# Turned products and row sums from column tiles of TensorE in the second attention

## The edit

In the second attention `mix` now takes the values (128 x 32, one head) as the stationary operand and the turned weights as the moving one. Each head's product comes out turned and lands in its own 32 partitions of PSUM; a second product with a 128 x 32 tile of ones gives the row sums, repeated over the same 32 partitions. ScalarE's exponentials no longer add up rows. VectorE takes the reciprocal of the repeated sums (128 x 256, twice a step) and multiplies (128 x 256, twice a step). TensorE turns the four graphs of the quotient back (`turn_back`) into the bank of the projections, from where ScalarE's exponential and VectorE's ELU read. The sums for the scores are made turned in the same manner, so that one turn (`turn_parts`) and its copy go; GpSimd splits them in four operations in place of five. The moments of the rows are written to `X` directly, and the addition of EPS goes from GpSimd to VectorE. The orders within a step are rearranged.

```diff
                 def summands(t, j):
                     for g in range(QG):
-                        mm = pe.matmul(T_[:, g * 2 * H:(g + 1) * 2 * H], xnT[(j - 1) % 2][:, g * P:(g + 1) * P],
-                                       wa[:, :], start=True, stop=True)
+                        mm = pe.matmul(T_[g * n:(g + 1) * n, 0:P], wa[:, :], xnT[(j - 1) % 2][:, g * P:(g + 1) * P],
+                                       start=True, stop=True)
...
-                def turn_parts(t, j):
...
                 def mix(t, j, u0):
...
-                            c = slice(u * P + i * hs, u * P + (i + 1) * hs)
-                        mm = pe.matmul(O_[ph % 2][:, c], p_i, hsb[ph][:, c], start=True, stop=True)
+                    else:
+                        for part in range(2):
+                            at = slice((2 * part + u % 2) * P, (2 * part + u % 2 + 1) * P)
+                            for i in range(4):
+                                c = slice(u * P + i * hs, u * P + (i + 1) * hs)
+                                mm = pe.matmul(O_[u // 2][i * hs:(i + 1) * hs, at],
+                                               ones_col[:, :] if part else hsb[ph][:, c],
+                                               pT[k][:, i * P:(i + 1) * P], start=True, stop=True)
                     mm.then_inc(o_done, 1)
+
+                def turn_back(t):
+                    q = t - 5
+                    pe.wait_ge(h_copied, NQ + min(t - 1, NQ))
+                    pe.wait_ge(hp_done, NQ + 2 * (q + 1))
+                    for g in range(QG):
+                        mm = pe.transpose(H_[:, g * P:(g + 1) * P], hp[q % 2][:, g * P:(g + 1) * P], ident[:, :])
+                    mm.then_inc(turned_back, 1)
...
                             ins = act.activation(ps[k][:, i * P:(i + 1) * P], es[k][:, i * P:(i + 1) * P], ACT.Exp,
                                                  bias=negm[ph if l == 0 else u][:, i:i + 1],
-                                                 accum_out=rowsum[ph][:, 4 * u + i:4 * u + i + 1])
+                                                 accum_out=None if l else rowsum[ph][:, i:i + 1])
...
+                def exp_turned(t):
+                        q = t - 5
+                        act.wait_ge(turned_back, q + 1)
+                        act.activation(ex[q % 2][:, :], H_[:, :], ACT.Exp, bias=minus_one[:, :]).then_inc(ex_done, 1)
...
+                def add_eps(t):
+                    var = moment(groups, P + 1, P + 2)
+                    dve.tensor_scalar(var, var, EPS, None, ALU.add).then_inc(eps_added, 1)
...
+                def divide(t, half):
+                    q = t - 4
+                    n = NQ + 2 * q + half + 1
+                    dve.wait_ge(o_done, NQ + q * QG + 2 * (half + 1))
+                    dve.reciprocal(inverse[:, :], O_[half][:, 2 * P:4 * P]).then_inc(rinv_done, 1)
+                    dve.wait_ge(rinv_done, n)
+                    dve.tensor_tensor(hp[q % 2][:, 2 * half * P:2 * (half + 1) * P], O_[half][:, 0:2 * P], inverse[:, :],
+                                      ALU.mult).then_inc(hp_done, 1)
...
-                    dve.scalar_tensor_tensor(mn[k][:, :], ex[k][:, :], 1.0, hp[k][:, :], ALU.min,
+                    dve.scalar_tensor_tensor(mn[k][:, :], ex[k][:, :], 1.0, H_[:, :] if l else hp[k][:, :], ALU.min,
                                              ALU.max).then_inc(elu_done, 1)
```

More of the change, by code:

```diff
@@ L104, in two @@
             return [sb(f"{name}{k}", shape, dt) for k in range(2)]
-        mv = [sb(f"mv{k}", [P, 2, QG, 2]) for k in range(RQ)]
         st = [sb(f"st{k}", [P, 2, QG, 6]) for k in range(RQ)]
-        neghalf = sb("neghalf", [P, 2 * QG])
+        neghalf = sb("neghalf", [P, 2, QG])
         minus_one = sb("minus_one", [P, 1])
@@ L113, in build_program @@
         hsb = [sb(f"hsb{k}", [P, QG * P]) for k in range(4)]
-        sums = two("sums", [P, QG, 2 * HEADS[1]])
-        rest = [sb(f"rest{k}", [P, QG, 2 * HEADS[1]]) for k in range(2)]
-        parts = two("parts", [P, QG, P // QG], BF16)
+        sumsT = two("sumsT", [P, P])
+        high = sb("high", [P, P], BF16)
+        low = sb("low", [P, P])
+        middle = sb("middle", [P, P], BF16)
         partsT = two("partsT", [P, P], BF16)
+        not_first, third = sb("not_first", [P, 1]), sb("third", [P, 1])
         pick_i = sb("pick_i", [P, QG, HEADS[1], P], BF16)
@@ L126, in build_program @@
         pT = two("pT", [P, 4 * P])
-        rowsum = [sb(f"rowsum{k}", [P, QG * max(HEADS)]) for k in range(4)]
-        rinv = sb("rinv", [P, QG * max(HEADS)])
+        rowsum = [sb(f"rowsum{k}", [P, QG]) for k in range(4)]
+        rinv = sb("rinv", [P, QG])
+        ones_col = sb("ones_col", [P, P // HEADS[1]])
+        inverse = sb("inverse", [P, 2 * P])
         hp = two("hp", [P, QG * P])
@@ L263, in xcols, with moment, of_step @@
             return X[:, bass.ds(q * QG, QG), lo:hi]
+        def moment(groups, lo, hi):
+            first, last = groups[0], groups[-1]
+            rows = X[:, QG * first:QG * last + QG, lo:hi].rearrange("p (q g) m -> p q g m", g=QG)
+            return rows[:, ::max(last - first, 1), :, :].rearrange("p q g m -> p q (g m)")
+        def of_step(l, t):
+            return [q for q in (t - 5 - l, t + 1) if 0 <= q < NQ]
         def graph(q, g, lo, hi):
@@ L369, in _ @@
             pool.memset(le[:, :, 0:1], 1.0)
-            pool.memset(neghalf[:, :], -0.5)
+            pool.memset(neghalf[:, :, :], -0.5)
             pool.memset(minus_one[:, :], -1.0)
             pool.memset(pc[:, :], 0.0)
-            for k in range(2):
-                pool.memset(parts[k][:, :, :], 0.0)
             pool.iota(tile_no[:, :], [[P, 2]], base=0, channel_multiplier=1, allow_small_or_imprecise_dtypes=True)
@@ L391, in pool_held, with deviations, scale_rows @@
                     pool.sem_inc(absorbed, 1)
-            def deviations(l, t, lo, hi):
+            def deviations(l, t):
                 n = l * MOMENTS + t + 2
-                var = mv[t % RQ][:, lo:hi, :, 1].rearrange("p n g -> p (n g)")
-                pool.wait_ge(moments, n)
-                pool.tensor_scalar(var, var, EPS, None, ALU.add).then_inc(eps_added, 1)
+                groups = of_step(l, t)
+                var = moment(groups, P + 1, P + 2)
                 pool.wait_ge(eps_added, n)
-                pool.tensor_tensor(var, var, neghalf[:, 0:(hi - lo) * QG], ALU.pow).then_inc(rstd, 1)
+                pool.tensor_tensor(var, var, neghalf[:, 0:len(groups), :], ALU.pow).then_inc(rstd, 1)
                 pool.wait_ge(rstd, n)
-            def scale_rows(q, m):
+            def scale_rows(q):
                 n = NQ + q + 1
                 wait(pool, xT_done, n - 2)
-                pool.tensor_tensor(xn[q % 2][:, :, :], X[:, QG * q:QG * q + QG, 0:P], each(m[:, :, 1], P),
+                rows = X[:, QG * q:QG * q + QG, :]
+                pool.tensor_tensor(xn[q % 2][:, :, :], rows[:, :, 0:P], each(rows[:, :, P + 1], P),
                                    ALU.mult).then_inc(xn_ready, 1)
@@ L417, in split_sums @@
             def split_sums(q):
+                s = sumsT[q % 2]
                 pool.wait_ge(sums_copied, q + 1)
[L420 to L430, removed]
+                pool.tensor_scalar(high[:, :], s[:, :], not_first[:, :], None, ALU.mult).then_inc(split, 1)
+                pool.wait_ge(split, q * SPLIT_LINKS + 1)
+                pool.tensor_tensor(low[:, :], s[:, :], high[:, :], ALU.subtract).then_inc(split, 1)
+                pool.wait_ge(split, q * SPLIT_LINKS + 2)
+                pool.tensor_scalar(middle[:, :], low[:, :], third[:, :], None, ALU.mult).then_inc(split, 1)
+                pool.wait_ge(split, q * SPLIT_LINKS + 3)
+                if q > 1:
+                    pool.wait_ge(s_done, NQ + (q - 1) * QG)
+                pool.tensor_tensor(partsT[q % 2][:, :], low[:, :], middle[:, :], ALU.subtract).then_inc(split, 1)
             for l in range(2):
                 for t in range(-1, NQ + 8 + 2 * l):
-                    first, second = t + 1 < NQ, 0 <= t - 5 - l < NQ
-                    if l and second:
+                    if l and 0 <= t - 6 < NQ:
                         add_elu(t - 6)
@@ L439, in _ @@
                     if l and 0 <= t < NQ:
[L440 to L446, removed]
+                        scale_rows(t)
+                    if of_step(l, t):
+                        deviations(l, t)
                     b, part = divmod(t - 8 - 2 * l, BQ)
@@ L524, in project @@
                     pe.wait_ge(xT_copied, G + 1)
+                    if l and there(t, 5, NQ):
+                        pe.wait_ge(elu_done, NQ + t - 4)
                     for g in range(QG):
@@ L591, in mix @@
                         pe.wait_ge(h_copied, G + 1)
-                        wait(pe, hp_done, G - 1)
+                        if l == 0:
+                            wait(pe, hp_done, G - 1)
+                    if l and u % 2 == 0 and q:
```

(150 more changed lines are left out.)

65 lines of the change are left out of this document (28 added, 37 removed).

## What the kernel has to compute

```python
def _L1_gnn_ref(x, adj, W, a):          # x: 128 x 128 x 128, W: 4 x 128 x 32
    Wh = einsum('bnf,hfd->bhnd', x, W)
    e = ei[:, :, :, None] + ej[:, :, None, :]      # ei, ej: products of Wh with a
    e = where(e > 0, e, 0.2 * e)
    e = where(adj > 0, e, -9e15)
    att = softmax(e, axis=-1)
    h = einsum('bhij,bhjd->bhid', att, Wh)
    return elu(h.transpose(0, 2, 1, 3).reshape(B, N, 128))

x = x + _L1_gnn_ref(_layernorm(x), adj, ...)
x = x + _L1_ffn_ref(_layernorm(x), ...)
```

## Baseline

| what | before |
|---|---|
| time, median of 3 runs | 1446.24 us |
| the profiled execution: its time | 1451.59 us |
| the profiled execution: its span | 1449.8 us |
| TensorE matmul (PE) busy | 1270.0 us (88%) |
| VectorE (DVE) busy | 1211.1 us (84%) |
| ScalarE (ACT) busy | 1014.4 us (70%) |
| GpSimd (POOL) busy | 865.7 us (60%) |
| mean granted TensorE clock | 0.915 of full speed |

### Profiler output for the unedited kernel

The page is one execution under the profiler, slowest core; times in us unless marked ns, Lnnn a source line. Parts: engine busy times, 40 slices in busy tenths (PEclk is TensorE's granted clock), DMA queues, the critical chain, the costliest instruction groups (busy, mean ns, idle before and its releaser), DMA issues. The chain is left out here.

```text
span 1449.8 us, 38157 instructions
## 1 busy us (share of the span) xinstructions
PE 1270.0 (88%) x10450; PEld 1183.1 (82%) x10450; DVE 1211.1 (84%) x4768; ACT 1014.4 (70%) x3638; POOL 865.7 (60%) x1040
## 2 busy tenths in 40 slices
PE   5898888617999999969999999999984499999998
PEld 4787877517999999967888888988873499999997
DVE  2899989749999999955789899899885499999997
ACT  3877777405666666638989899899881266666665
POOL 2378887775555555553447777677656455555554
PEclk9999999758999999978999999889995699999999
DMA  7811111111222222247000000000000122222221
GB/s 193 174 36 34 35 35 33 37 49 39 72 69 68 68 74 67 63 112 205 1 7 19 24 22 20 22 24 16 24 24 30 48 66 65 73 70 70 67 70 35
DMA packets 114126, 82.08 MB, mean 57 GB/s; under 512 B 22952, under 2 KB 105404, under 8 KB 113921
## 3 DMA queue, kind: packets, MB, share of 16 engines
q1 hardware_dynamic: 95808, 45.38, 13.2%
q0 software_dynamic: 18112, 34.27, 7.1%
HBM read 43.44 MB, written 39.66 MB: 57 GB/s over the span
## 5 line engine op out<-in xcount | busy, mean ns | idle before, releaser
L853 ACT ACTIVATE hh<-bank,wst 128x128 f32<-128x128 f32 x1240 | 354.8, 369 | 184.2 <-PE bank L701 184.2
L701 PE MATMUL bank<-xsT,wst 128*128 128x128 f32 x2480 | 331.1, 277 | 0.0
L713 PE MATMUL bank<-experts,hh 128*128 x2480 | 329.1, 276 | 1.1 <-ACT hh L853 1.1
L452 POOL DMA_INDIRECT rows_by_pair<-X,idx_rows x256 | 257.1, 1004 | 97.3 <-issue 90.2
L701 PEld LDWEIGHTS bank<-xsT,wst 128*128 128x128 f32 x2480 | 304.7, 194 | 0.0
L713 PEld LDWEIGHTS bank<-experts,hh 128*128 128x128 f32 x2480 | 303.4, 193 | 1.5 <-issue 1.5
L769 ACT ACTIVATE ps<-es,negm 128x128 f32<-128x128 f32 x640 | 251.0, 414 | 18.0 <-DVE es L943 17.7
L474 POOL DMA_INDIRECT out_dram<-yo,xs x155 | 160.6, 1036 | 147.6 <-issue 84.3
L474 POOL DMA_INDIRECT between_blocks<-yo,xs x155 | 162.2, 1047 | 137.4 <-DVE yo L1248 72.6
L600 PE MATMUL bank<-hsb,pT 128*128 128x32 f32 (+1 forms) x1280 | 183.9, 291 | 0.8 <-ACT pT L779 0.8
L600 PEld LDWEIGHTS bank<-hsb,pT 128*128 128x128 f32 x1280 | 173.3, 210 | 2.1 <-issue 1.0
(11 more groups left out here) (147 smaller groups left out, 2417.1 us busy)
## 6 DMA issues: line engine op xcount, KB each, us to landing
xs<-rows_by_pair SPq DMA_DIRECT2D x310, 66.5 KB
X<-in_x_dram SPq DMA_DIRECT2D x32, 256.0 KB, 4.1
X<-between_blocks SPq DMA_DIRECT2D x32, 256.0 KB, 3.8
experts<-in_L_ffn_W_dram SPq DMA_DIRECT2D x32, 128.0 KB, 2.6
rows_by_pair<-X,idx_rows POOLq DMA_INDIRECT x256, 2.4
between_blocks<-yo,xs POOLq DMA_INDIRECT x155
out_dram<-yo,xs POOLq DMA_INDIRECT x155
rows_by_pair<-no_row SPq DMA_DIRECT2D x1, 1862.0 KB, 17.3
```

The costliest lines, as they stand in the source:

```text
L452: pool.indirect_dma_start(rows_dram, bass.IndirectOffsetOnAxis(ap=idx_rows[l][:, n:n + 1], axis=0), X[:, n, :], None).then_inc(scattered, 16)
L701: mm = pe.matmul(HH_[k][:, c * P:(c + 1) * P], wst[k][:, c // 2, (c % 2) * P:(c % 2 + 1) * P], xsT[k % 2][:, :], start=True, stop=True)
L713: mm = pe.matmul(y, hh[k % 2][:, 2 * e + c, :], w2_c.rearrange("p a d -> p (a d)"), start=(c == 0), stop=(c == 1))
L853: ins = act.activation(hh[k % 2][:, c, :], HH_[k][:, c * P:(c + 1) * P], func, bias=wst[k][:, c // 2, HID + c % 2:HID + c % 2 + 1])
```

## On the chip

Change in run time: +3.3%.

The changed kernel takes 1499.95 us (median of 4 runs, 1497.2 to 1500.73); the kernel before took 1449.36 us beside it. The ratio is 1.0332, with a 95% interval of 1.0301 to 1.0362: slower by about 50 us.

What follows compares the result with a forecast made beforehand. VectorE alone was to bound the second attention: a step of 14.2 to 15.4 us in place of 13.6 adds 19 to 58 us over 32 steps. Forecast 1486 us, range 1450 to 1540 us.

Steps and rivals of the forecast that it cites:

- The price of the reciprocal: VectorE, second attention: 5.75 ns an element carried to 256 elements gives 1.6 us, twice a step.
- VectorE's load: VectorE's busy time in a second-attention step: 12.1 us becomes 15.3 us, or 14.2 us at best.
- the stalls shrank: VectorE's small negated maximum: some 0.28 of its 450 ns, four times a step, look like a stall that may shrink.
- The multiply of half the width: VectorE, twice a step: about 0.35 us each, half of the 683 ns of the whole multiply.
- The step that was mis-sized: Second-attention step set by VectorE alone: 14.2 to 15.4 us in place of 13.6, 19 to 58 us more in 32 steps.
- the addition of EPS on VectorE: VectorE in each step: the addition moved from GpSimd costs 0.2 us.
- two cases for the 64 passes of the turned products: TensorE, per step: about 2.2 us with four column tiles at a time, 8.7 us one after another (time near 1555 us).
- no gain shows in the step, as predicted: ScalarE loses 16 accumulator reads a step, 209 ns each, partly hidden, and falls off the path; VectorE sets the step.
- the case of a reciprocal of 0.4 us: VectorE stays near 12 us, the step falls to about 12.9 us, the time to 1424 us; chance of faster 0.13.

## Afterwards

### Why the prediction was right

The direction and the place were right: 1486 us was predicted with a range of 1450 to 1540 us, and 1499.95 us was measured. The main cause of the slowdown is the reciprocal of the row sums, which VectorE now takes over 256 elements, twice in each of the 32 steps, at 1.75 us each. With each of these reciprocals alone replaced by an operation of 0.42 us that writes a constant, the changed kernel took 1445.66 us, 0.6% less than the kernel before; with two such reciprocals a step alone added to the kernel before, their result unread, it took 1502.14 us, 3.3% more, which is as much as the whole net loss. Within the second attention they are most of the loss and not all of it: its scores took 63.8 us longer (417.9 to 481.7 us), of which 52.6 us went when the reciprocals were replaced, and the reciprocals alone added 50.1 us. The net loss is smaller, 50.6 us, because all that lies ahead of these scores became 14.2 us shorter.

- **The price of the reciprocal.** The prediction carried the slope between 4 and 16 elements (170 to 239 ns, 5.75 ns an element) to 256 elements and got 1.6 us. Measured were 1748 ns. From 170 ns at 4 elements that is 6.3 ns an element, so the slope held over a factor of sixteen in size. An instruction of the same shape that multiplies and adds takes 415 ns. The Trainium skill says, in "VectorE: DVE Perf Modes", section "First, the fixed hardware budget", that the reciprocal runs as an iterative divide with a repeat count of 8. The trace agrees that an element costs several times what it costs in a plain operation (1748 against 415 ns for the same shape), but eight of the cycles of the page's 0.96 GHz would be 8.3 ns an element, an estimate from that page, and the measured 6.3 ns decides.

- **VectorE's load.** The prediction put VectorE at 15.3 us a step, or 14.2 us if the stalls shrank. Its busy time became 14.7 us (331.3 us in 22.5 steps). The stall shrank as supposed: the small negated maximum fell from 450 to 152 ns, 1.2 us a step. The multiply of half the width was taken at 0.35 us and measured 0.42 us. The longer reciprocals (0.3 us a step) and multiplies (0.15 us) make up most of the difference to 14.2 us.

- **The step that was mis-sized.** The step was predicted at 14.2 to 15.4 us and measured at 16.0 us, because the range let VectorE run without a gap at its lower end and with hardly any at its upper one. VectorE had been idle for 1.5 us of a step before (13.6 less 12.1); the prediction let this vanish, and 1.3 us of it stayed (16.0 less 14.7). In the 360 us of full steps VectorE waited 24 us in all, 1.1 us a step: 16.5 us for ScalarE's exponential of the gate, because its consumer had been moved forward, and 7 us for the chain of scores and products. With the gate-weight operations alone put back to their old slots this wait disappeared and the changed kernel took 1492.69 us, but the waits for scores and products grew from 7 to 14 us, and the gain is not clear of noise.

- **EPS.** The prediction paid 0.2 us a step for the addition of EPS on VectorE. With EPS alone put back on GpSimd it took 1485.78 us, 14 us less, and the scores of the second attention spanned 15.5 us less: 0.48 us a step, the 0.18 us of the operation and the rest in waits of the steps that follow.

- **A gain that the prediction left out.** It counted the second attention alone. All that lies ahead of the second attention's scores became 14.2 us shorter, 10 us of it before the first expert tile (323.9 to 313.8 us). Without this the loss would have been 62.7 us by the profiled executions, close to 1512 us, still inside the range. The rearranged order of VectorE alone, put into the kernel before, left its first tile at 323.8 us, and the changed kernel with EPS back on GpSimd kept its 313.0 us. What remains is that the moments are written in place and GpSimd's copy of them is dropped, by itself or together with the order; that was not tried alone and stays open. So it is partly luck that the total came as near to the prediction as it did: this gain and the longer step partly cancel.

- **TensorE.** The prediction had two cases for the 64 passes of the turned products: about 2.2 us a step if four column tiles run at a time, 8.7 us if one after another. Measured were 3.6 us of busy time a step (80.0 us in 22.5 steps), with edges of each group of 16 passes counted in; in one unit the 16 passes lie in 0.64 us, 40 ns a pass:

```profile
1003.01 0.43 PE L607 MATMUL bank<-pT,hsb 128*32 128x128 f32 x8
1003.25 0.40 PE L607 MATMUL bank<-pT,ones_col 128*32 128x128 f32 x8
```

  In the kernel before eight passes took 0.98 us, 122 ns each. The Trainium skill says, in "TensorEngine Tiling (Array Packing)", section "Key Properties", that tiles load weights and multiply independently of each other. The trace fits this: passes of 128 moving columns with 32 stationary ones take a third of the time of passes with 128 stationary columns, both at a granted clock of 1.00. Whether the shorter weight loads have a part in it was not tried by itself.

- **ScalarE.** From the start of the first to the end of the last, four exponentials of a unit took 1.57 us with their accumulator reads and take 1.26 us without. The engine fell from 92% to 71% busy, and no gain shows in the step, as predicted: ScalarE waited 77.2 us of the 360 us for VectorE's maxima.

The return of 54 us for 85 us of instruction time, when the reciprocals were replaced, shows the next limit. VectorE's busy time fell from 14.7 to 12.5 us a step, not to the 12.1 us that 2 x 1.33 us less would give, and its idle time grew from 1.3 to 1.6 us a step. Part of the busy time that came back is a stall beside GpSimd: a small product of two tiles in SBUF took 516 ns on average in the changed kernel and 1424 ns there. In the timeline of that run it ends with GpSimd's addition:

```profile
1000.93 1.85 DVE L1054 TENSOR_TENSOR oh<-eq,c 128x64 f32<-128x64 f32 x1
```

```profile
1001.48 1.21 POOL L427 TENSOR_TENSOR X<-X,mn 128x512 f32<-128x512 f32 x1
```

The same operation took 212 ns on average in the kernel before; here the first row's lasts until 1002.78 us; GpSimd's lasts until 1002.69 us. Between the two kernels without long reciprocals, the one before and this one, TensorE's busy share differs by 13.5 points (94.6%, which the prediction gave as 94%, and 81.1%) and the times by 0.6%. The prediction had priced the case of a reciprocal of 0.4 us at a step of 12.9 us and 1424 us; with an operation of 415 ns in its place the step was 14.1 us and the time 1445.66 us, so this other side was taken too low. This suggests that VectorE was already a bound of the kernel before, so that relief of the other two could not pay for more work on it; that was not tried by itself.

### What to carry to other kernels

Before a sum is laid out repeated, to save a broadcast, ask what the repeated form costs the engine that inverts it: the kernel before inverted 16 numbers per partition in 0.24 us, the changed one 512 in 3.5 us. A cost per element can be read from two small sizes of the same operation in the trace, and here it held within 9% up to sixteen times the larger one. Where three engines are near 90% busy, ask what the third pays before two of them are relieved: here the step followed the third's load. A small operation put on it can cost more than its duration when others wait behind it, as the addition of EPS did here (0.48 us a step for 0.18 us).

### What was not expected of the hardware

The 16 passes of a unit with 32 stationary and 128 moving columns took 0.64 us, less than the 0.98 us of the 8 passes with 128 stationary and 32 moving columns that they replaced, although they make the row sums besides. A pass with 8 moving columns and 128 stationary ones takes about as long as one with 32 (eight in 1.01 us), so the stationary load seems to set the pace of such passes; that was not tried by itself.

A short operation of VectorE with two operands in SBUF that begins while GpSimd adds or multiplies tiles of 128x512 lasts until that is over, whichever operation it happens to be. In the full steps (720 to 1080 us) of the kernel before, the changed one, the one with the reciprocals replaced and the one with them added, 76 of 78 such operations ended 0.02 to 0.17 us behind GpSimd's; the other two began within 2 ns of its start and did not wait. In the kernel before it was mostly the negated maximum:

```profile
1004.66 1.83 DVE L934 SCALAR_TENSOR_TENSOR negm<-nmx 128x4 f32<-128x4 f32 x1
```

```profile
1005.27 1.19 POOL L414 TENSOR_TENSOR X<-X,mn 128x512 f32<-128x512 f32 x1
```

The first ends at 1006.49 us, the second at 1006.46 us. The first also began 0.6 us ahead of the second, while GpSimd was still issuing a scatter of rows; what held it until the addition began is not shown. The Trainium skill says, in "SBUF — State Buffer", section "Who interferes with whom", that a VectorE instruction with two inputs in SBUF contends with a GpSimd instruction that reads SBUF. The trace agrees, with 1.83 us for an operation that takes 0.15 us when it meets none. In the changed kernel a multiply with an operand in PSUM that ran beside GpSimd's addition kept its 0.42 us, and the 64 reciprocals, which read PSUM alone, all took between 1742 and 1758 ns, though 21 of the 45 in the full steps lay beside such a GpSimd operation.
